# Masked-token attention: values transposed from an fp32 copy of the projection instead of from its high and low parts

**Profile.** One profiled execution on the slowest core, in us unless ns is written; L12 is line 12 of the kernel. 1 busy time (PEld: TensorE's weight loads), 2 busy tenths in 40 slices (PEclk: granted clock), 3 DMA queues, 4 the chain that ended last, 5 costly groups with the idle time before them and its releaser, 6 DMA issues. The chain is left out here.

```text
span 1611.8 us, 33099 instructions
## 1 busy us (share of the span) xinstructions
PE 1535.3 (95%) x10956; PEld 1218.7 (76%) x10956; DVE 1190.2 (74%) x2676; ACT 854.6 (53%) x2061; POOL 1340.9 (83%) x1078
## 2 busy tenths in 40 slices
PE   5989999999999999999999999999999999999984
PEld 4668787778777777777777777877777787778753
DVE  4587787878778787877878787777878777787743
ACT  4345555555555555555555555555555555655440
POOL 3467889898988989898898989889898988988864
PEclk9889999999999999999999999999999999999987
DMA  4433354454535445454544455454445444443501
GB/s 136 103 84 88 94 131 102 124 122 115 136 93 132 99 121 123 121 130 97 128 104 120 117 128 123 103 127 107 118 115 131 117 110 120 113 118 88 134 18 54
DMA packets 93810, 179.09 MB, mean 111 GB/s; under 512 B 24704, under 2 KB 24832, under 8 KB 93632
## 3 DMA queue, kind: packets, MB, share of 16 engines
q1 hardware_dynamic: 64448, 109.71, 29.4%
q0 software_dynamic: 29184, 67.17, 15.1%
HBM read 36.77 MB, written 33.55 MB: 44 GB/s over the span
## 5 line engine op out<-in xcount | busy, mean ns | idle before, releaser
L962 DVE TENSOR_REDUCE small_mxp<-max_scores 108x1 f32<-108x270 f32 x1280 | 547.9, 436 | 266.7 <-PE max_scores L1182 243.3
L812 ACT ACTIVATE small_Pt<-scores,small_kbias 108x270 f32<-108x270 f32 x1280 | 551.5, 483 | 363.3 <-PE scores L1201 357.9
L634 POOL TENSOR_TENSOR small_Pacc<-small_Pacc,small_Pt 108x540 f32<-108x540 f32 x384 | 520.7, 1356 | 124.0 <-ACT small_Pt L812 117.5
L1182 PE MATMUL max_scores<-small_ops 128*108 128x270 f32 x1280 | 417.9, 333 | 16.0 <-DVE small_mxp L962 14.2
L1213 PE MATMUL ctx_psum<-small_Pt,small_V 108*64 108x270 f32 x2560 | 317.6, 395 | 0.0
L994 DVE RECIPROCAL small_rsum<-small_rsum 128x67 f32<-128x67 f32 (+1 forms) x512 | 240.7, 532 | 78.7 <-ACT small_rsum L748 73.4
L1182 PEld LDWEIGHTS max_scores<-small_ops 128*108 128x108 f32 x1280 | 220.6, 175 | 86.5 <-issue 42.1
L1198 PE MATMUL scores<-small_ops 128*108 128x270 f32 x1280 | 271.3, 292 | 2.7 <-ACT small_Pt L812 2.7
L1213 PEld LDWEIGHTS ctx_psum<-small_Pt,small_V 108*64 108x64 f32 x2560 | 186.1, 139 | 111.1 <-issue 5.7
L1201 PE MATMUL scores<-small_ops 128*108 128x270 f32 x1280 | 265.7, 289 | 0.0
L1198 PEld LDWEIGHTS scores<-small_ops 128*108 128x108 f32 x1280 | 192.9, 174 | 21.8 <-issue 8.3
(11 more groups left out here) (115 smaller groups left out, 2365.2 us busy)
## 6 DMA issues: line engine op xcount, KB each, us to landing
small_ops<-small_H SPq DMA_DIRECT2D x512, 135.0 KB
small_ops<-small_L SPq DMA_DIRECT2D x256, 135.0 KB
small_ops<-small_mrow SPq DMA_DIRECT2D x128, 2.1 KB
small_xg<-x_rows,small_idx POOLq DMA_INDIRECT x80, 4.0
small_xtail<-x_rows,small_idx POOLq DMA_INDIRECT x80, 4.6
out_rows<-small_xtail,small_idx POOLq DMA_INDIRECT x80, 3.7
out_rows<-small_xg,small_idx POOLq DMA_INDIRECT x80, 3.8
wqT_sb<-wqT SPq DMA_DIRECT2D x1, 1024.0 KB, 5.4
```

Of the source, the lines that this page charges most:

```text
L634: nc.gpsimd.tensor_tensor(acc, other, t["Pt"][:R, p0], ALU.add).then_inc(pacc_step, 1)
L812: nc.scalar.activation(t["Pt"][:R, (NT * s + k) % f.NP, half, :], ST[(2 * (NT * h + k) + half) % 3][:R, 0:H], ACT.Exp, bias=t["kbias"][:R, ...
L962: nc.vector.tensor_reduce(t["mxp"][:R, h % 2, m // 2, m % 2:m % 2 + 1], MX[m % 2][:R, 0:H], AX.X, ALU.max).then_inc(mx_red, 1)
L1182: nc.tensor.matmul(MX[m % 2][:R, 0:H], ops[:, OPA, tile_cols(m // 2)], ops[:, OPB, half_cols(m % 2)], start=True, stop=True).then_inc(mx_r ...
```

**Starting point.**

| what | value |
|---|---|
| time, median of 3 runs | 1613.91 us (1612.84 to 1618.62) |
| profiled execution: its time, its span | 1613.59 us, 1611.8 us |
| matmuls (PE): busy time, share of the span | 1535.3 us, 95% |
| POOL (GpSimd) | 1340.9 us, 83% |
| DVE (VectorE) | 1190.2 us, 74% |
| ACT (ScalarE) | 854.6 us, 53% |
| mean granted clock of TensorE | 0.977 of full speed |

**Computes.**

```python
xt = jnp.transpose(x, (0, 2, 1))
q = xt @ Wq.T
qh = q.reshape(B, T, NH, dk).transpose(0, 2, 1, 3)
scores = scale * jnp.einsum('bhqd,bhkd->bhqk', qh, qh)
cmask = mask[:, None, None, :]
rmask = mask[:, None, :, None]
logits = (scores * cmask + (1.0 - cmask) * NEG) * rmask
attn = jax.nn.softmax(logits, axis=-1)
ctx = jnp.einsum('bhqk,bhkd->bhqd', attn, qh)
ctx = ctx.transpose(0, 2, 1, 3).reshape(B, T, D)
out = ctx @ Wo.T
return x + jnp.transpose(out, (0, 2, 1))
```

**Change tried.** For the form with 540 columns a third buffer `q` keeps the projection as plain fp32: ScalarE copies each half from PSUM into it, ahead of the copy that makes H. The job V waits for `q` and no longer for L, and transposes each token tile of `q` with one fp32 transpose in place of the two matmuls. H and L are made from PSUM as before. The larger form ("middle") keeps the two matmuls, and `ctx_side` is padding in a form that isn't used here.

```diff
+        self.keeps_q = split and self.C <= 540
...
+        q_kept = sem("q_kept")
...
+            if f.keeps_q:
+                keep("q", [P, 2, f.C], F32)
...
+                keep("ctx_side", [P, 32], F32)
...
                         cols = slice(half * H, half * H + H)
+                        if f.keeps_q:
+                            nc.scalar.copy(t["q"][:, g % 2, cols], MB[bank][:, 0:H]).then_inc(q_kept, 1)
                         nc.scalar.copy(t["H"][:, g % 2, cols], MB[bank][:, 0:H]).then_inc(hi_done, 1)
...
                         g, part = arg
-                        pe.wait_ge(lo_done, 2 * (PAIRS * b + g) + 2)
+                        pe.wait_ge(q_kept if f.keeps_q else lo_done, 2 * (PAIRS * b + g) + 2)
                         for i in range(min(4, NT - 4 * part)):
                             cols = tile_cols(4 * part + i)
+                            if f.keeps_q:
+                                last = nc.tensor.transpose(mb[:R, P * i:P * i + P], t["q"][:, g % 2, cols],
+                                                           identR[:].bitcast(F32))
+                                continue
                             nc.tensor.matmul(mb[:R, P * i:P * i + P], t["H"][:, g % 2, cols], identR[:],
                                              start=True, stop=False)
                             last = nc.tensor.matmul(mb[:R, P * i:P * i + P], t["L"][:, g % 2, cols], identR[:],
```

**Predicted.** TensorE, busy for 95% of the span, was taken to bound the kernel. 1613.9 - 30 (TensorE's saving) + 3 (saving lost to waits) + 1 (the copy) = 1588 us, range 1577 to 1603 us.

**Effect.** Run time stayed within half a per cent, down by 0.35%.

The changed kernel takes 1610.76 us (median of 8 runs, 1607.28 to 1612.18), the kernel before 1615.47 us (median of 8, 1612.84 to 1618.62): ratio 0.9965, 95% interval 0.9952 to 0.9978. The gain is real, and it is about 5 us where 26 us were forecast. The profiled execution took 1610.40 us, its span is 1608.6 us.

A forecast was written before the change was run, and what follows sets the result against it.

The forecast's parts named there:

- What came off TensorE: Value jobs: 640 matmuls removed, 62 us, and 320 fp32 transposes added, 32 us; about 30 us less of TensorE's time.
- the 3 us taken off: Places such as 903.95 us, behind a one-tile value step: TensorE's saving becomes a longer wait for VectorE; 3 us lost.
- The copy's price: Projection halves: ScalarE's copy makes VectorE wait some 0.2 us; counted as 0.01 us for each of 128 halves, 1 us.
- slower case: Each half: VectorE's wait and late exponentials reach TensorE in full, 128 x 0.39 = 50 us, 1634 us; slower by over 0.5%: 0.04.

**Why the prediction was wrong.**

The kernel became faster, as forecast, but by 0.35% (ratio 0.9965, 0.9952 to 0.9978) and not by 1.6%: 1610.8 us measured, 1588 us predicted, outside the range of 1577 to 1603 us. The kernel runs 16 batches; times per batch and per step below are means over the 14 middle batches of one trace, and a step is written (head, token tile).

**What came off TensorE was priced rightly.** The forecast took 0.097 us for each of the 640 fp32r matmuls removed and 0.10 us for each of the 320 transposes, 30 us in all. In the changed kernel four fp32 transposes take 0.36 us from the first start to the next matmul, 0.09 us each. In the three steps with a four-tile job and no one-tile job, (0,2), (5,0) and (6,3), the step became shorter by 0.363, 0.332 and 0.305 us, where four times 0.097 us (per token tile two matmuls less, one transpose more) is 0.39 us.

**The main cause: about half of those 30 us run into a wait for another engine right behind the value job or a step later.** The step that failed is the 3 us taken off for places like the one where a maximum matmul waited 0.62 us for VectorE: the runs show 16 x 1.12 = 18 us in its place, some 15 us of them in steps in which TensorE waits. A TensorE that is busy for 95% of the span was taken to bound the kernel at nearly every place, and apart from that one place only the waits ahead of the value matmuls (3.1 us) were read, not those that stand behind them. With the transposes alone, no copy made and the low part left out of the values, a batch still got only 0.82 us shorter and not 20 x 0.097 = 1.94 us; the kernel took 1601.9 us against 1613.4 us, a ratio of 0.9932 (0.9909 to 0.9955), 12 us of the 30. Of the missing 1.12 us per batch:

- The four one-tile jobs, expected to give 4 x 0.097 = 0.39 us, give nothing. With the copy and the four-tile transposes kept and the two matmuls put back in the one-tile jobs alone, a batch took 93.19 us against 93.25 us. With the transposes alone, TensorE waits right behind them: 0.20 us in step (0,3) for ScalarE to copy the values of the four-tile job out of their bank, and 0.66 us in (6,4) for VectorE's reduction, where it waited 0.62 us before.
- Step (4,0) gives 0.12 us and (4,1) takes 0.12 us back, so its four-tile job, expected to give 0.39 us, gives nothing either. In the changed kernel TensorE waits 0.34 us there for the PSUM bank that VectorE has still to read, and then 0.17 us twice for VectorE's reductions (once before).
- The other three four-tile steps fall 0.15 us short of 3 x 0.388 us. Nearly all of that, 0.13 us, isn't a wait: from the maximum matmul right behind the four transposes to the matmul after it, 0.20 us pass and not 0.16 us, and the trace shows no wait there. The cause is open.
- (5,1), (5,4) and (7,2) are longer by 0.06, 0.07 and 0.13 us. In (5,1) the scores wait for exponentials and in (7,2) a maximum matmul waits for VectorE; what lengthens (5,4) is open.

These come to 1.19 us; other steps, (5,2) and those in which nothing was changed, give 0.07 us back.

**The copy's price was mis-sized.** It was taken at 1 us, as a wait of VectorE of 0.2 us per projection half, since ScalarE is busy for 53% of the span and waits 358 us for the scores. The runs show 93.252 - 92.820 = 0.43 us per batch (the whole change against the transposes alone), 7 us in the whole kernel, and on another path: through the exponentials. The forecast had that path only in its slower case, at 8 x 0.39 = 3.1 us per batch. These two excerpts are from the timelines of the ninth batch, from step (5,0) to the first scores of (5,1). The kernel before:

```profile
883.29 0.39 ACT L733 CAST small_H<-misc 128x270 fp32r<-128x270 f32 x1 [0.82 <-PE misc L1248]
883.57 0.65 ACT L771 CAST small_ctxT<-small_ctx 128x540 fp32r<-128x540 f32 x1
884.12 0.87 ACT L812 ACTIVATE small_Pt<-scores,small_kbias 108x270 f32<-108x270 f32 x2
884.73 0.41 PE L1198 MATMUL scores<-small_ops 128*108 128x270 f32 x2
```

and the changed kernel:

```profile
883.46 0.39 ACT L740 COPY small_q<-misc 128x270 f32<-128x270 f32 x1 [0.81 <-PE misc L1256]
883.63 0.41 PE L1209 MATMUL scores<-small_ops 128*108 128x270 f32 x2
883.74 0.39 ACT L741 CAST small_H<-misc 128x270 fp32r<-128x270 f32 x1
884.01 0.66 ACT L779 CAST small_ctxT<-small_ctx 128x540 fp32r<-128x540 f32 x1
884.56 0.28 PE L1206 MATMUL scores<-small_ops 128*108 128x270 f32 x1
884.56 0.88 ACT L820 ACTIVATE small_Pt<-scores,small_kbias 108x270 f32<-108x270 f32 x2
885.12 0.17 PEld L1206 LDWEIGHTS scores<-small_ops 128*108 128x108 f32 x1 [0.50 <-ACT small_Pt L820]
885.12 0.37 PE L1206 MATMUL scores<-small_ops 128*108 128x270 f32 x1 [0.27 <-ACT small_Pt L820]
```

Before, the exponentials began 0.61 us ahead of the next scores. Now they begin in the same moment as the first of them, because copy, high part and context cast run one behind the other ahead of them; the second score matmul then waits for the PSUM bank that the first of the two exponentials has to read. Of the head start of 0.61 us the copy takes 0.28 us (from its start to that of the high part), and TensorE, which comes 0.33 us earlier, takes the rest, so the two halves of the change work against each other here. With the copy alone, without the transposes, 0.33 us of head start were left, the second score matmul's weights already waited 0.17 us, and (5,1) grew by 0.085 us instead of 0.349 us. That the chain of three is what holds it up was shown at the other such place, ahead of step (1,1), by moving the context cast alone behind the exponentials: step (1,1) went from 1.79 us back to 1.59 us, its time before the change, and the untouched step (5,1) stayed at 1.47 us. The kernel then took 1605.9 us, a ratio of 0.9937 (0.9914 to 0.9960). The Trainium skill, page "Perfetto Trace Analysis", section "Tensor Engine Instruction (MATMUL, LD_WEIGHTS)", says that ScalarE's and VectorE's queues are strictly first in, first out. These rows agree: the last score matmul of step (5,0) ended at 884.04 us, and the exponentials still came after all three.

**The start of the kernel wasn't in the sum.** In the changed kernel's trace it lost 3.2 us up to the second batch (170.0 us against 166.8 us). ScalarE waited 7.5 us there for the transfers of the operands of the first heads, against 2.2 us before. Each of these is a single trace, but all four measured kernels with both the copy and the transposes begin their second batch at 169.2 to 170.5 us, and those with one or neither at 164.2 to 167.6 us. Putting the wait for the low part back didn't recover it (169.3 us). The cause is open; the mean granted clock between 30 and 65 us was 0.71 of full speed in both traces.

Per batch: 1.94 us expected, less the 1.12 us that didn't arrive even without the copy, less 0.43 us for the copy, leaves 0.39 us. Over the 14 middle batches that is 5.5 us; 3.2 us are lost up to the second batch and 0.9 us won in the last batch and the tail, so the span is 3.2 us shorter (1608.6 against 1611.8 us).

**What to carry to other kernels.**

An engine that is busy for 95% of the span isn't its limit in every step. Before counting n instructions x their spacing, look at the next wait of that engine behind each place, and count nothing where another engine ends a wait within the same or the next step, as in (4,0) and (4,1) here. For an engine that is half idle, a mean share says nothing on an added instruction: look at the places where it has several pieces of work in a row ahead of the one that others wait for, and measure the slack there. It is less than the head start of the exponentials: they began 0.61 us ahead of the next scores, but the bank comes free only when the first of them has ended (two take 0.87 us), and with 0.33 us of head start left TensorE already waited. Two halves of a change that each shift one side of the same wait are to be priced together: the copy cost 3 to 4 us alone and 7 us with the transposes.

**What was not expected of the hardware.**

An fp32 transpose of a 128 x 108 tile took 0.09 us of TensorE's time, no more than one fp32r matmul of the same tile by the identity (0.097 us), although a plain fp32 matmul has two records in the trace (2560 for the 1280 products of the exponentials with the values) and a transpose has one (320 for 320). But the matmul that follows four such transposes took 0.04 to 0.05 us longer to the start of its successor (0.20 us against 0.16 us behind the fp32r matmuls), about a tenth of what four transposes save.

The steady part of the kernel repeats to a hundredth of a microsecond: in steps that no edit touched, such as (2,0) to (3,4), the means of the changed kernel and of all five experiments agree within 0.002 us, while whole executions of one kernel spread over several us (1607.28 us at a mean granted clock of 0.979, 1612.18 us at 0.974). Against the kernel before, the same ten steps are 0.07 us shorter in all six; no run shows why. A difference of 0.2 us per batch, which the total times alone would hardly separate, is plain in the step times.
